# A graph layer and eight experts: routing by notes in DRAM, and expert outputs added into a sum in DRAM

## The diff under test

The routing block is gone. Each finished strip of the graph layer chooses its experts and its places in DRAM by itself ("choose", "rank", "order"), and GpSimd sends each token's number and gate weight as a note of 8 bytes to that place: one indirect DMA for each of 64 columns of 128 notes. Behind the last unit the notes are read back, and four matmuls with an owner table give the tokens and gates of all slots. The weights of four matrices are split in the last blocks of the graph layer, those of the other twelve behind it, ten of these by VectorE and two by GpSimd. The layer's residual output is stored to `sums` in DRAM. In the expert loop VectorE copies the slot's gate, ScalarE scales the output by it, and the store adds to the token's row in `sums` (`compute_op=ALU.add`); as before, each store waits until the one before it has landed. `combine` is replaced by two DMAs from `sums` to the output, DRAM to DRAM. The blocks of the adjacency matrix come in the same order.

```diff
-            for kind, n in (("exp", e), ("relu", e + 1), ("x2", e + 2), ("row", e + 3), ("norm", e + 4),
-                            ("turned", e + 6)):
-                inside[min(n, end)].append((kind, unit))
-            for kind, n in (("turn", e + 4), ("logit", e + 6)):
-                after[min(n, end)].append((kind, unit))
+            for kind, n in (("exp", e), ("relu", e), ("x2", e + 1), ("row", e + 1), ("norm", e + 2),
+                            ("turned", e + 3), ("choose", e + 4), ("weigh", e + 5), ("order", e + 5)):
+                if n <= end or kind not in ("choose", "weigh", "order"):
+                    inside[min(n, end)].append((kind, unit))
+            for kind, n in (("turn", e + 1), ("logit", e + 2), ("rank", e + 3)):
+                if n <= end:
+                    after[n].append((kind, unit))
+            unit.late = e + 5 > end
+        for n, at in HIGH_AT.items():
+            inside[at].append(("high", n))
+        for n, at in LOW_AT.items():
+            inside[at].append(("low", n))
...
+        for n in range(len(MATRICES)):
+            src, stage_n = matrix(n)[0], stage[n % STAGES]
+            if n >= STAGES:
+                sp.wait_ge(*low_by(n - STAGES))
+            elif n >= STAGES - 2:
+                sp.wait_ge(deg_made, max(plan.columns_by))
+            elif n % 2 == 0:
+                free(plan.holders[kept + n // 2])
+            sp.dma_start(stage_n.rearrange("p (k f) -> p k f", f=src.shape[1]), src.rearrange("(k p) f -> p k f", p=P)
+                         ).then_inc(weights_loaded[n], 16)
+            if n == STAGES + 1:
+                for k in range(kept):
+                    free(plan.holders[k])
+                sp.dma_start(b1a[:, :, :], b1.rearrange("e f -> (e f)").partition_broadcast(P)).then_inc(b_loaded, 16)
+                sp.dma_start(b2a[:, :, :], b2.rearrange("e f -> (e f)").partition_broadcast(P)).then_inc(b_loaded, 16)
+        sp.wait_ge(b_loaded, 32)
...
+        def store_x2(unit):
+            pool.wait_ge(x2_ready, unit.u + 1)
+            if unit.u >= 2:
+                pool.wait_ge(x2_stored[unit.u % 2], 16 * (unit.u // 2))
+            pool.dma_start(of_unit(sums, unit), acc[:, unit.tile:unit.tile + unit.count, :]
+                           ).then_inc(x2_stored[unit.u % 2], 16)
+        def store_rows(unit):
+            pool.wait_ge(xh_ready, unit.u + 1)
+            pool.dma_start(of_unit(rows, unit), xh[:, unit.u % 2, 0:unit.count, :]
+                           ).then_inc(rows_stored[unit.u % 2], 16)
+        def send_notes(unit):
+            pool.wait_ge(place_ready, unit.u + 1)
+            pool.wait_ge(note_ready, unit.u + 1)
+            for n in range(unit.count):
+                for k in range(2):
+                    to = place[:, unit.u % 2, k, n:n + 1].bitcast(U32)
+                    pool.indirect_dma_start(notes, bass.IndirectOffsetOnAxis(ap=to, axis=0),
+                                            note[:, unit.u % 2, k, n, :], None).then_inc(notes_sent[unit.u % 2], 16)
+        def low_part(n):
+            _, high, low = matrix(n)
+            pool.wait_ge(weights_high, n + 1)
+            if MATRICES[n][0]:
+                pool.wait_ge(block_done, parts_free(MATRICES[n][1]))
+            pool.tensor_tensor(low, stage[n % STAGES], high.bitcast(F32), ALU.subtract).then_inc(low_by_p, 1)
         pool.wait_ge(z_low, NT)
+        pool.memset(zeros, 0.0).then_inc(zeros_set, 1)
+        pool.wait_ge(zeros_set, 1)
+        pool.dma_start(sums[N:N + P, :], zeros).then_inc(cleared, 16)
+        pages = notes.rearrange("(c p r) d -> p c (r d)", p=P, c=PAGES // P)
+        for k in range(PAGES // P):
+            pool.dma_start(pages[:, k, :], zeros).then_inc(cleared, 16)
+        pool.wait_ge(cleared, 16 * (1 + PAGES // P))
         load_x(units[0])
         load_x(units[1])
         for unit in units:
             if unit.u + 2 < len(units):
                 load_x(units[unit.u + 2])
-            pool.wait_ge(xh_ready, unit.u + 1)
-            pool.dma_start(of_unit(rows, unit), xh[:, unit.u % 2, 0:unit.count, :]
-                           ).then_inc(rows_stored[unit.u % 2], 16)
-        for n in range(EARLY):
-            weights.low_part(pool, n, early[n])
+            if unit is units[-2]:
+                for n in BY_POOL:
+                    low_part(n)
+            store_x2(unit)
+            store_rows(unit)
+            send_notes(unit)
+        for q in range(2):
+            pool.wait_ge(notes_sent[q], 16 * 2 * sum(v.count for v in units[q::2]))
+        pool.dma_start(paged[:, :, :], pages).then_inc(notes_loaded, 16)
         for q in range(2):
             pool.wait_ge(rows_stored[q], 16 * len(units[q::2]))
+            pool.wait_ge(x2_stored[q], 16 * len(units[q::2]))
...
+        def high_part(n):
+            _, high, _ = matrix(n)
+            second, e = MATRICES[n]
+            act.wait_ge(weights_loaded[n], 16)
+            if second:
+                for unit in units:
+                    if unit.tile // SUB == e:
+                        act.wait_ge(x2_stored[unit.u % 2], 16 * (unit.u // 2 + 1))
+                        act.wait_ge(xh_ready, unit.u + 1)
+            else:
+                act.wait_ge(block_done, 1 + max(b.n for b in plan.mult if b.j == e))
+            act.activation(high, stage[n % STAGES], ACT.Copy).then_inc(weights_high, 1)
...
+        high_part(4)
+        high_part(5)
+        weigh(units[-3])
+        normalise_rows(units[-2])
+        high_part(6)
         turned_rows(units[-2])
-        weights.high_part(act, 2, early[2])
+        normalise_rows(units[-1])
+        high_part(7)
         turned_rows(units[-1])
-        for n in range(3, EARLY):
-            weights.high_part(act, n, early[n])
+        high_part(8)
+        weigh(units[-2])
+        for n in range(9, 12):
+            high_part(n)
...
+        def choose(unit):
+            n, out = unit.count, unit.u % 2
+            if unit.u == 0:
+                dve.wait_ge(gate_loaded, 32)
+                step(dve.tensor_scalar(region[:, 0, :], consts[:, at_const["expert"]], float(N), None, ALU.mult))
+            dve.wait_ge(logits_made, pairs_by(unit.u + 1))
+            step(dve.tensor_tensor(lg[:, 0:n, :], ps_gate[:, unit.tile:unit.tile + n, :],
+                                   gb[:, :, :].broadcast_to([P, n, E]), ALU.add))
+            for k in range(n):
+                last = dve.max(best[:, k, :], lg[:, k, :])
+            step(last)
...
+            dve.tensor_tensor(mask[:, out, 0:n, :], hot[:, 0, 0:n, :], hot[:, 1, 0:n, :], ALU.add
+                              ).then_inc(mask_ready, 1)
...
+        def order(unit):
+            n, out = unit.count, unit.u % 2
+            tiles = slice(unit.tile, unit.tile + n)
+            dve.wait_ge(rank_made, unit.u + 1)
+            step(dve.tensor_tensor(lg[:, 0:n, :], ps_rank[:, tiles, :], region[:, :, :].broadcast_to([P, n, E]), ALU.add))
+            step(dve.tensor_tensor(cand[:, :, 0:n, :], hot[:, :, 0:n, :],
+                                   lg[:, 0:n, :].unsqueeze(1).broadcast_to([P, 2, n, E]), ALU.mult))
+            step(dve.tensor_reduce(spot[:, :, 0:n], cand[:, :, 0:n, :], AX.X, ALU.add))
+            if unit.u >= 2:
+                dve.wait_ge(notes_sent[out], sent_by(unit.u))
+            dve.tensor_copy(place[:, out, :, 0:n], spot[:, :, 0:n]).then_inc(place_ready, 1)
+            if unit.u == 0:
+                dve.wait_ge(number_set, 1)
+            dve.tensor_copy(note[:, out, :, 0:n, 0], number[:, tiles].unsqueeze(1).broadcast_to([P, 2, n]))
+            dve.wait_ge(exp_ready, unit.u + 1)
+            step(dve.tensor_scalar(col[:, 2, 0:n], col[:, 1, 0:n], 1.0, None, ALU.add))
+            step(dve.reciprocal(note[:, out, 0, 0:n, 1], col[:, 2, 0:n]))
+            dve.tensor_tensor(note[:, out, 1, 0:n, 1], note[:, out, 0, 0:n, 1], col[:, 1, 0:n], ALU.mult
+                              ).then_inc(note_ready, 1)
...
+        def tables():
+            lane = consts[:, at_const["row"]]
+            dve.wait_ge(slots_made, 1)
+            dve.tensor_scalar(ids[:, :], ps_slots[:, 0, :], float(N), float(N - 1), ALU.add, ALU.min)
+            step(dve.tensor_scalar(owner[:, 0, :], ps_slots[:, 0, :], 0.0, lane, ALU.is_equal, ALU.mult))
+            dve.scalar_tensor_tensor(dst[:, :], ps_slots[:, 0, :], float(N), owner[:, 0, :], ALU.add, ALU.add)
+            dve.tensor_copy(gates[:, :], ps_slots[:, 1, :])
...
+        choose(units[-3])
+        x2(units[-2])
+        row_moments(units[-2])
+        x2(units[-1])
+        count(units[-3])
+        order(units[-3])
+        row_moments(units[-1])
+        low_part(6)
+        choose(units[-2])
+        low_part(7)
+        count(units[-2])
+        order(units[-2])
+        choose(units[-1])
+        low_part(8)
+        order(units[-1])
+        slots()
+        for n in range(9, 13):
+            low_part(n)
+        tables()
+        for n in range(13, len(MATRICES)):
+            low_part(n)
```

(216 more changed lines are left out.)

370 lines of the change are left out of this document (102 added, 268 removed).

## What the kernel has to compute

```python
# x [4096, 256], adj [4096, 4096]
def gnn(x, adj, w):
    A = adj + eye
    d = rsqrt(sum(A, axis=1))
    return elu(((A * d[:, None] * d[None, :]) @ x) @ w)

def ffn(x, gate_w, gate_b, w1, b1, w2, b2):      # E = 8, K = 2
    topk_vals, topk_idx = top_k(x @ gate_w + gate_b, 2)
    weights = two_hot(topk_idx, softmax(topk_vals))          # [4096, 8]
    h = relu(einsum('sh,ehf->sef', x, w1) + b1)              # f = 512
    return einsum('seh,se->sh', einsum('sef,efh->seh', h, w2) + b2, weights)

x = x + gnn(layernorm(x), adj, w)
x = x + ffn(layernorm(x), gate_w, gate_b, w1, b1, w2, b2)
```

## Baseline

| | before |
|---|---|
| median of 3 runs | 890.48 us (890.34 to 890.58) |
| profiled execution, its own time | 890.47 us |
| its span | 888.7 us |
| mean granted TensorE clock | 0.908 |
| PE / PEld busy | 726.1 us (82%) / 684.7 us (77%) |
| DVE / ACT / POOL busy | 563.2 / 381.8 / 195.5 us |
| DMA | 163.56 MB, mean 184 GB/s |

### One profiled run, no edit

How to read it: one execution, slowest core, us unless ns; L and a number is a source line. 1 busy time by engine, 2 the same in 40 slices (tenths; PEclk the granted TensorE clock), 3 DMA queues, 4 the chain that set the end, 5 groups by cost and what they waited for, 6 DMA issues and landing times. The chain is left out here.

```text
span 888.7 us, 15563 instructions
## 1 busy us (share of the span) xinstructions
PE 726.1 (82%) x5424; PEld 684.7 (77%) x5425; DVE 563.2 (63%) x961; ACT 381.8 (43%) x513; POOL 195.5 (22%) x185
## 2 busy tenths in 40 slices
PE   5878989999999999999995112489999999999800
PEld 5878989999999999999995101378888888888700
DVE  3665775777768655885666299555555555555446
ACT  4757565445555545655654233122222222222223
POOL 0000000000000000110000657145555555455300
PEclk9989889999999999999997555599999999999955
DMA  9969877765865775666541141412222222222179
GB/s 339 408 272 370 338 281 292 280 238 195 323 231 204 287 267 176 223 221 237 194 135 47 61 141 48 165 61 66 77 67 71 66 75 71 65 71 71 54 245 327
DMA packets 49476, 163.56 MB, mean 184 GB/s; under 512 B 5840, under 2 KB 26576, under 8 KB 36880
## 3 DMA queue, kind: packets, MB, share of 16 engines
q1 hardware_dynamic: 35920, 131.64, 40.6%
q0 software_dynamic: 9152, 27.01, 9.3%
q10 hardware_dynamic: 4352, 4.20, 1.4%
HBM read 145.13 MB, written 17.69 MB: 183 GB/s over the span
## 5 line engine op out<-in xcount | busy, mean ns | idle before, releaser
L760 PE MATMUL ps_prod<-w1r,w2l 128*128 128x256 f32 x1664 | 309.2, 287 | 11.6 <-DVE w2l L614 7.9
L760 PEld LDWEIGHTS ps_prod<-w1r,w2l 128*128 128x128 f32 x1664 | 264.9, 195 | 12.5 <-DVE w2l L614 8.7
L760 PE MATMUL ps_prod<-w1l,w2l 128*128 128x256 f32 x832 | 237.8, 286 | 0.0
L760 PEld LDWEIGHTS ps_prod<-w1l,w2l 128*128 128x128 f32 x832 | 162.1, 195 | 0.0
L614 DVE TENSOR_TENSOR w2l<-raw,w2l 128x2048 fp32r<-128x2048 f32 x49 | 112.3, 2291 | 76.1 <-ACT w2l L477 76.1
L477 ACT ACTIVATE w2l<-raw 128x2048 fp32r<-128x2048 f32 x49 | 93.7, 1912 | 99.7 <-PE ps_prod L760 84.8
L1204 POOL DMA_INDIRECT parts<-yo,dst x71 | 70.1, 987 | 116.7 <-DVE yo L1261 116.4
L435 POOL DMA_DIRECT2D xe<-x_in x9 | 6.9, 767 | 395.2 <-DVE w1l L639 319.1
L1231 ACT ACTIVATE hr<-ps_ht 128x512 fp32r<-128x512 f32 x71 | 42.4, 597 | 117.6 <-PE ps_ht L1318 117.6
L1310 PE MATMUL ps_o<-w2r,hr 128*128 x284 | 85.7, 302 | 4.1 <-issue 2.5
L1310 PE MATMUL ps_o<-w2l,hr 128*128 x284 | 80.3, 283 | 0.0
(11 more groups left out here) (171 smaller groups left out, 1301.8 us busy)
## 6 DMA issues: line engine op xcount, KB each, us to landing
raw<-adj_in SPq DMA_DIRECT2D x49, 1024.0 KB, 5.9
raw<-adj_rows_in SPq DMA_DIRECT2D x25, 1024.0 KB, 6.9
spare_r<-adj_in SPq DMA_DIRECT2D x8, 1024.0 KB, 5.0
y<-parts SPq DMA_DIRECT2D x32, 256.0 KB, 8.9
spare_l<-adj_in SPq DMA_DIRECT2D x7, 1024.0 KB, 4.8
spare_l<-adj_rows_in SPq DMA_DIRECT2D x6, 1024.0 KB, 9.0
b1a<-w_in SPq DMA_DIRECT2D x10, 512.0 KB, 4.3
acc<-x_in SPq DMA_DIRECT2D x8, 512.0 KB, 12.1
```

Of the source, the lines that this page charges most:

```text
L760: last = pe.matmul(halves[b.group.half][:, i, :], lhs, rhs, start=(b.first and sub == 0 and i % 2 == 0 and q == 0), stop=(b.closes and sub ...
```

## On the chip

The kernel now needs 4.2% more time.

The kernel became slower: 927.87 us as the median of 4 runs (926.52 to 928.13) against 890.53 us (4 runs), a ratio of 1.0415 with a 95% interval of 1.0397 to 1.0433.

What follows compares the result with a forecast made beforehand. A row of four stages, the change acting on the two where TensorE does little: 890.5 - 36 (routing) + 3 (graph layer) - 20 (copy) + 4 (expert loop) = 841 us, between 818 and 878, chance of faster 0.82.

Steps and rivals of the forecast that it cites:

- that edge: Expert loop: an adding store fits if it needs less than about 3.5 us; put at that limit, loop 4 us longer.
- The failed step: Expert loop, period 3.9 us: the adding store was to make the loop only 4 us longer.
- the rival's 937: Expert loop: adding store needs 5 us to land, period about 5.3, 100 us more, kernel about 937; chance of slower 0.16.
- small steps in queues that TensorE waits for: Graph layer: routing moved under it was to cost perhaps 3 us.
- what follows the last block: Last block's end to first gather: about 56 us instead of 92.6, mostly a GpSimd queue; a gain of 36.
- at half clock: Kernel before, last block's end to first gather: all 92.6 us said to pass at half clock.
- the copy: Kernel's end: copying 4.2 MB in and out instead of combining, 13 to 26 us, about 19; a gain of 20.

## Review

### Why the prediction was wrong

**The main cause is the adding store in the expert loop.** Each such store waits for the one before it, lands 3.8 us after the start of its issue, and the next is issued about 0.77 us later: 4.6 us a slot, where the loop before took 3.78 us from store to store. In the kernel before, with nothing changed but that its scatter adds (to a tensor that is filled beforehand), the loop from the first gather to the last store's issue went from 278.4 to 339.8 us; in the changed kernel it takes 345.4 us, and with the store turned back into a plain one 295.1 us. The loop's 67 us exceed the whole loss of 37.

The prediction had the mechanism, but not its size. It said that an adding store fits if it lands in less than about 3.5 us, put it at that edge, and gave the loop 4 us more; and it named a landing of 5 us, with 937 us in the end, as the way to the slower side. The failed step is this term: 4 us, where the loop lost 67. Its limit was too loose: with 0.77 us from a landing to the next issue, a store has to land in 3.78 - 0.77 = 3.0 us to be hidden. The plain one with 2.4 us does, the adding one with 3.8 us does not, and what is over, 0.8 us, is paid by each of 71 slots: some 57 us, where the adding alone made the loop of the kernel before 61.4 us longer. The measured 927.9 us lie 9 us below the rival's 937, but its parts do not: the loop lost 67 instead of 100, and the graph layer 27 instead of 3.

The wait for the store before is part of the program's correctness. The Trainium skill, "DMA: Bandwidth & Descriptors", section "Rules for kernel authors", says that an accumulating DMA reads its destination and writes it later, so that another accumulate of the same bytes which lands in between is lost, and that one has to wait for the earlier one's semaphore. No run here shows such a loss. With two tensors used in turn, two stores that follow each other have no bytes in common, but there the second tensor was left out of the output.

**A second limit lay behind the first.** With the adding stores of even and odd slots sent to two tensors, so that a store waits for the one two slots before, the loop still took 317.1 us. In GpSimd's queue the gather of the fourth next slot stands behind the store of this one and is issued 0.30 us after it; the store waits for an output that is now scaled on ScalarE first, and takes 1.59 us to issue instead of 0.98. With the gather ahead of the store as well, the loop took 273.5 us, with the adding as slow as ever. The gather ahead of the store alone gave 338.8 us: the chain of stores binds first, the late gathers second. The second limit also fits what the plain store left, 17 of the 67 us, though no run had the plain store and the gather ahead of it together. The prediction did not look at where the gathers stand.

**The graph layer: +26.8 us instead of 3.** The prediction took the routing of each strip for small steps in queues that TensorE waits for, at 3 us in all. This is a second term that was too small. Between 320 and 500.7 us TensorE waits 10.6 us for normalised rows and 7.4 us for choices of experts, where before, in its last 140 us of blocks, it had waited 1.5 us in all; and from 350 to 450 us its mean granted clock is 0.93 instead of 1.00, which is 14 us at 1.2 GHz and at most 7 us of work lost. Less the 1.5 us of before, that is some 23 of the 27. The closer dates of a strip's steps cost 9 us when put alone into the kernel before. What the other 18 are made of is argued from these waits and the clock; no run took them away. Two attempts to put TensorE's steps one or two blocks later moved the waits to ScalarE, VectorE and GpSimd, and the last block ended at 512 and 516 us. Which dates would hide the routing stays open.

**Right: what follows the last block.** The prediction counted 16 us until the places of the third last unit are ordered, 29 us of GpSimd's queue (16 note issues of 1.3 us, two weight splits and four stores), and 11 us for the landing and what follows, 56 us in all; it was 57.5 instead of 92.5 us. The middle is right: the notes, splits and stores run from 512.8 to 542.6 us. The ends are off by 4 us each, and it is luck that they cancel: GpSimd waits for the places for 12 us instead of 16, and from the last note to the first gather at 558.2 us it takes 15.6 instead of 11. (The stretch before was not all at half clock, as the prediction says: the granted clock was 0.64 in its first 20.9 us and 0.50 behind them.)

**Right: the copy.** The 19 us expected were the middle of 13 us, if bytes count once, and 26, if twice; the copy took 15.4 us at 272 GB/s, which for 4.2 MB is once, at a lower rate than the 322 GB/s assumed. From the last store's issue on the end shrank by 21.6 us, 20 were forecast.

### What to carry to other kernels

A store that waits for the one before it is a loop of its own: its period is the landing and the time until the next issue, to be set against the loop's own period without it, and an operation whose landing time no row shows is to be priced by a range around that limit and not at its edge, since what is over is paid in every step. A second destination for such a chain, and in its queue what the next steps need (the gathers) ahead of what waits, brought this loop from 345 to 273.5 us; the cost of joining the two destinations was not measured and has to be set against it. Work that is moved under a busy engine is free only if that engine has no step of it in its own queue that may come too early.

### What the runs showed of the hardware

- An indirect store of 128 rows of 1 KB took about 0.98 us to issue and 2.4 us to land (from the start of the issue) when it wrote, and 1.59 and 3.8 us when it added, also where the next one was mostly issued 3.6 us behind it, before it had landed.
- An indirect store of 128 notes of 8 bytes took 7.0 us to land (median of 64): 7.7 us for the 48 that were issued while the graph layer's blocks were loading (370 to 500 us), 3.8 us for the 16 behind its last block.
- Two DMAs of 2.1 MB from DRAM to DRAM, on two queues at once, took 14.1 and 15.0 us.
